# Non-local attention block: two of three query blocks turned by VectorE instead of one, key blocks contiguous, score copies of 768 columns

### What is the reference?

```python
def _L0_conv_ref(x, w1, b1, w2, b2, w3, b3, w4, b4):   # x [8, 256, 48, 48] float32
    x_theta = conv1x1(x, w1, b1)                       # 256 -> 128 channels, 2304 pixels
    x_phi = conv1x1(x, w2, b2)
    x_g = conv1x1(x, w3, b3)
    x_g = x_g.reshape(B, -1, C_MID)                    # [8, 2304, 128]: 18 consecutive pixels of a channel
    x_theta = x_theta.reshape(B, -1, C_MID)            # are 18 rows of keys
    x_phi = x_phi.reshape(B, C_MID, -1)
    att = jnp.einsum('bnc,bcm->bnm', x_theta, x_phi)   # [8, 2304, 2304]
    att = jax.nn.softmax(att, axis=-1)
    y = jnp.einsum('bnm,bmc->bnc', att, x_g)
    y = y.reshape(B, C_MID, H, W)
    x_last = conv1x1(y, w4, b4)
    return x + x_last
```

### What does the change do?

Query blocks 0 and 1 of three are transposed by VectorE, three `turn_span` of 768 columns for each, and moved by sixteen DMAs of twice the bytes; eight of them are issued by SyncE and eight by ScalarE. TensorE transposes query block 2 alone, two key blocks at a time. A key block is now 128 consecutive columns of `prob`, where it was every 18th column. So that the values stand in the same order, g is written to DRAM and read back in rows of keys. VectorE copies scores in 768 columns out of two PSUM banks. The rounding and the remainder run on pairs of key blocks.

```diff
-    SLOTS = 3
-    RING = 4
-    RES = 3
-    LAG = 3
+    DUBS = UNITS // 2
+    PAIR = 2
+    PAIRS = BLOCKS // PAIR
+    TURNED = 2
+    RING = 3
+    RES = 2
+    LAG = 4
...
-    unit_tick = [t for t, n in enumerate((2, 1, 1, 2, 1, 2, 1, 2, 1, 2, 1, 2)) for _ in range(n)]
+    unit_tick = [t for t, n in enumerate((2, 2, 2, 2, 2, 2, 1, 1, 1, 1, 1, 1)) for _ in range(n)]
...
-    QUAD_COLS = PIX // QUADS
-    QUAD_AT = {7: 0, 8: 1, 10: 2, 11: 3}
+    SPAN = BLOCKS // PARTS
+    MOVED = 2
+    TURN_AT = {4 + q * PARTS + k: (q, k) for q in range(MOVED) for k in range(PARTS)}
+    MOVE_AT = {max(TURN_AT) + 1 + r * QUADS // 2 + i: (r, QUADS // 2 + i) for r in range(QUADS) for i in range(QUADS // 2)}
...
-        quads = sb("quads", [P, QUADS, BLOCKS, QUAD])
-        pt_hi = sb("pt_hi", [P, RING, COLS], F32R)
-        pt_lo = sb("pt_lo", [P, RING, COLS], F32R)
+        quads = sb("quads", [P, MOVED, QUADS, BLOCKS, QUAD])
+        pt_hi = sb("pt_hi", [P, RING, GROUP, QUADS, PAIR, QUAD], F32R)
+        pt_lo = sb("pt_lo", [P, RING, GROUP, QUADS, PAIR, QUAD], F32R)
...
-        ps_s = ps("ps_s", [P, SLOTS, BANK])
-        ps_t = ps("ps_t", [P, SLOTS, BANK])
+        ps_s = ps("ps_s", [P, 4, BANK])
+        ps_t = ps("ps_t", [P, TURNED, BANK])
...
SyncE:
-                for k in range(QUADS):
-                    sp.wait_ge(quad_turned, QUADS * steps_before + k + 1)
-                    for r, b in [(k, b) for b in range(k + 1)] + [(r, k) for r in range(k)]:
-                        sp.dma_start(prob[b * QUAD:(b + 1) * QUAD, s % 2, 0, r * QUAD_COLS:(r + 1) * QUAD_COLS],
-                                     quads[r * QUAD:(r + 1) * QUAD, b, :, :].rearrange("p t a -> p (t a)")
+                sp.wait_ge(span_turned, MOVED * PARTS * (steps_before + 1))
+                for r in range(QUADS):
+                    for b in range(QUADS // 2):
+                        sp.dma_start(prob[b * QUAD:(b + 1) * QUAD, s % 2, 0:MOVED, r * BLOCKS * QUAD:(r + 1) * BLOCKS * QUAD],
+                                     quads[r * QUAD:(r + 1) * QUAD, :, b, :, :].rearrange("p q t a -> p q (t a)")
                                      ).then_inc(block_moved, 16)
+            def store_g(n, c, first=False):
+                sp.wait_ge(g_staged, STEPS * n + c + 1)
+                if not first:
+                    for part in range(GPARTS):
+                        sp.wait_ge(g_back[part], 16 * n)
+                sp.dma_start(bass.AP(g_rows.tensor, c * COLS, [[PIX, P], [1, COLS]]),
+                             g_stage[:, c % 2, :]).then_inc(g_out[c % 2], 16)
+            def load_g(n, part, first=False):
+                for i in range(2):
+                    sp.wait_ge(g_out[i], 16 * (STEPS // 2) * (n + 1))
+                if not first:
+                    sp.wait_ge(turned, PAIRS * STEPS * n - PAIRS + G_AT[part] // PAIR + 1)
+                cols = slice(part * COLS, (part + 1) * COLS)
+                sp.dma_start(g_lo[:, cols].bitcast(F32).rearrange("p (b m) -> p b m", b=GPART),
+                             bass.AP(g_rows.tensor, part * GPART * MID * P,
+                                     [[MID, P], [MID * P, GPART], [1, MID]])).then_inc(g_back[part], 16)
...
GpSimd:
-                    for key in block0_keys(t):
-                        nc.gpsimd.tensor_tensor(pt0(pt_lo, slot), turned_block(s, key), pt0(pt_hi, slot).bitcast(F32),
+                    if t % PAIR == 1:
+                        k = t // PAIR
+                        pool.wait_ge(hi0_ready, PAIRS * g_step + k + 1)
+                        nc.gpsimd.tensor_tensor(ring_moved(pt_lo, k), moved_pair(s, k), ring_moved(pt_hi, k).bitcast(F32),
                                                 ALU.subtract).then_inc(lo0_ready, 1)
...
TensorE:
-                    for q in range(1, GROUP):
-                        last_mm = nc.tensor.transpose(ps_t[:, t % SLOTS, (q - 1) * MID:q * MID],
-                                                      prob[:, s % 2, q, t::BLOCKS], ident[:, :])
-                    last_mm.then_inc(turned, 1)
+                    if t % PAIR == 0:
+                        k = t // PAIR
+                        if PAIRS * g_step + k >= TURNED:
+                            pe.wait_ge(lo_ready, PAIRS * g_step + k - TURNED + 1)
+                        for j in range(PAIR):
+                            last_mm = nc.tensor.transpose(ps_t[:, (PAIRS * g_step + k) % TURNED, j * MID:(j + 1) * MID],
+                                                          prob[:, s % 2, MOVED, (t + j) * MID:(t + j + 1) * MID], ident[:, :])
+                        last_mm.then_inc(turned, 1)
...
ScalarE:
+                    if t % PAIR == 0:
+                        act.wait_ge(turned, PAIRS * g_step + k + 1)
+                        nc.scalar.activation(ring_turned(pt_hi, k), turned_pair(g_step, k), ACT.Copy).then_inc(hi_ready, 1)
+                    else:
+                        if t == 1:
+                            act.wait_ge(block_moved, 16 * MOVES * (g_step + 1))
+                        nc.scalar.activation(ring_moved(pt_hi, k), moved_pair(s, k), ACT.Copy).then_inc(hi0_ready, 1)
...
+                    if t in MOVE_AT and has_next(s, last):
+                        move_square(g_step + 1, (s + 1) % STEPS, *MOVE_AT[t])
...
VectorE:
-                nc.vector.tensor_scalar(prob[:, s % 2, q, part * UNIT:(part + 1) * UNIT], ps_s[:, u % SLOTS, 0:UNIT],
+                nc.vector.tensor_scalar(prob[:, s % 2, q, part * 2 * UNIT:(part + 1) * 2 * UNIT].rearrange("p (u c) -> p u c", u=2),
+                                        ps_s[:, at:at + 2, 0:UNIT],
...
-                src = prob[:, s % 2, 0, b * QUAD_COLS:(b + 1) * QUAD_COLS].rearrange("p (e t) -> p t e", t=BLOCKS)
-                nc.vector.transpose(quads[:, b, :, :], src).then_inc(quad_turned, 1)
+                dve.wait_ge(probs_ready, GROUP * PARTS * steps_before + q * PARTS + k + 1)
+                nc.vector.transpose(quads[:, q, :, k * SPAN:(k + 1) * SPAN, :].rearrange("p b t a -> p t b a"),
+                                    prob[:, s % 2, q, k * PART:(k + 1) * PART].rearrange("p (t b e) -> p t b e", t=SPAN, b=QUADS)
+                                    ).then_inc(span_turned, 1)
```

More of the change, by code:

```diff
@@ L46, in nonlocal_block @@
     STEP_UNITS = GROUP * UNITS
-    SLOTS = 3
-    RING = 4
+    DUBS = UNITS // 2
+    STEP_DUBS = GROUP * DUBS
+    PAIR = 2
+    PAIRS = BLOCKS // PAIR
+    TURNED = 2
+    RING = 3
     XS = 3
-    RES = 3
-    LAG = 3
+    RES = 2
+    LAG = 4
     GPARTS = 6
     GPART = BLOCKS // GPARTS
-    assert GPART * MID == COLS
+    assert GPART * MID == COLS and PART == BLOCKS // PARTS * MID
     assert MID == P and PIX == BLOCKS * MID and BLOCKS == GROUP * STEPS and PIX == UNITS * UNIT
-    assert STEP_UNITS % SLOTS == 0 and BLOCKS % SLOTS == 0 and (BLOCKS * STEPS) % RING == 0
-    assert STEPS % RES == 0 and STEPS % XS == 0 and STEPS % 2 == 0 and LAG <= SLOTS < RING
+    assert UNITS % 2 == 0 and BLOCKS % PAIR == 0 and (STEP_DUBS * STEPS) % 2 == 0 and PAIRS % RING == 0
+    assert STEPS % RES == 0 and STEPS % XS == 0 and STEPS % 2 == 0 and LAG <= PAIR * (RING - 1)
     CHUNKS = {1: (0, 1), 2: (2, 3), 3: (4,), 4: (5,)}
@@ L65, in nonlocal_block @@
     T_PROJ = 12
-    unit_tick = [t for t, n in enumerate((2, 1, 1, 2, 1, 2, 1, 2, 1, 2, 1, 2)) for _ in range(n)]
+    unit_tick = [t for t, n in enumerate((2, 2, 2, 2, 2, 2, 1, 1, 1, 1, 1, 1)) for _ in range(n)]
     UNITS_AT = {t: [u for u in range(STEP_UNITS) if unit_tick[u] == t] for t in range(T_PROJ)}
+    DUBS_AT = {t: [u // 2 for u in UNITS_AT[t] if u % 2] for t in range(T_PROJ)}
     EXP_AT = {unit_tick[UNITS * (q + 1) - 1] + 1 + p: (q, p) for q in range(GROUP) for p in range(PARTS)}
@@ L174, in nonlocal_block @@
         g_ready = sem("g_ready")
+        g_out = [sem(f"g_out{i}") for i in range(2)]
+        g_back = [sem(f"g_back{i}") for i in range(GPARTS)]
         scores_copied = sem("scores_copied")
@@ L214, in bank, with banks, moved_pair, ring_moved @@
             i = FIRST_PROJ.index((c, part)) % FIRST_BANKS
[L215 to L226, removed]
+            return (ps_t[:, 0, :], ps_t[:, 1, :], ps_o, ps_y)[i][:, 0:COLS]
+        def banks(s, d):
+            return 2 * ((s + d) % 2)
+        def moved_pair(s, k):
+            return prob[:, s % 2, 0:MOVED, :].rearrange("p q (r t a) -> p q r (t a)", r=QUADS, t=BLOCKS)[
+                :, :, :, PAIR * k * QUAD:PAIR * (k + 1) * QUAD]
+        def ring_moved(tensor, k):
+            return tensor[:, k % RING, 0:MOVED, :, :, :].rearrange("p q r j a -> p q r (j a)")
+        def ring_turned(tensor, k):
+            return tensor[:, k % RING, MOVED, :, :, :].rearrange("p r j a -> p j r a")
+        def turned_pair(steps_before, k):
+            return ps_t[:, (PAIRS * steps_before + k) % TURNED, 0:PAIR * MID].rearrange("p (j r a) -> p j r a", j=PAIR, r=QUADS)
+        def ring_block(tensor, t):
+            return tensor[:, t // PAIR % RING, :, :, t % PAIR, :].rearrange("p q r a -> p (q r) a")
```

(106 more changed lines are left out.)

54 lines of the change are left out of this document (23 added, 31 removed).

### What did one profiled run look like?

One profiled execution on the slowest core, in us unless ns is written; L12 is line 12 of the kernel. 1 busy time (PEld: TensorE's weight loads), 2 busy tenths in 40 slices (PEclk: granted clock), 3 DMA queues, 4 the chain that ended last, 5 costly groups with the idle time before them and its releaser, 6 DMA issues.

```text
span 1452.9 us, 26049 instructions
## 1 busy us (share of the span) xinstructions
PE 1385.7 (95%) x8496; PEld 1342.1 (92%) x8496; DVE 1167.9 (80%) x3439; ACT 993.4 (68%) x2888; POOL 712.1 (49%) x1123
## 2 busy tenths in 40 slices
PE   7899999999999999999999999999999999999997
PEld 7799998999899998999989999999999999998996
DVE  5867898778987788777888778887788877888885
ACT  3666767667676777676767667676667766677675
POOL 3455545554545545555465544655446554463333
PEclk9899999999999999999999999999999999999999
DMA  3232223422233222322332223223332333222321
GB/s 96 63 113 77 66 57 85 121 66 68 66 101 95 66 75 70 108 77 68 83 82 86 79 74 88 77 79 85 80 85 66 88 90 81 81 57 78 85 62 59
DMA packets 78119, 115.68 MB, mean 80 GB/s; under 512 B 15264, under 2 KB 53408, under 8 KB 77984
## 3 DMA queue, kind: packets, MB, share of 16 engines
q1 hardware_dynamic: 63968, 94.69, 25.0%
q10 hardware_dynamic: 14016, 19.34, 3.7%
HBM read 38.47 MB, written 18.87 MB: 39 GB/s over the span
## 4 chain that ended last, share of the span: by engine, by line
PE 56%; DVE 40%; issue 1%; SPq 1%; DMA 1%; ACT 0%; POOL 0%; DVEq 0%; ACTq 0%
DVE prob L683 14%; DVE quads L714 13%; PE ps_t L501 8%; PE ps_s L384 8%; PE ps_s L382 7%; PE ps_s L383 7%; DVE pt_lo L705 7%; PE ps_y L382 6%; PE ps_y L384 6%; PE ps_y L383 6%; PE ps_s L390 4%; DVE y_lo L696 3%; DVE phi_hi L673 1%; PE ps_o L433 1%; SPq L254 1%
## 5 line engine op out<-in xcount | busy, mean ns | idle before, releaser
L354 POOL TENSOR_TENSOR pt_lo<-prob,pt_hi 128x128 fp32r<-128x128 f32 x864 | 398.3, 466 | 569.8 <-ACT pt_hi L635 569.6
L683 DVE TENSOR_SCALAR_CACHE_REDUCE prob<-ps_s 128x384 f32<-128x384 f32 x864 | 456.8, 549 | 161.1 <-PE ps_s L384 116.0
L630 ACT ACTIVATE pt_hi<-ps_t 128x256 fp32r<-128x256 f32 x864 | 331.8, 384 | 344.2 <-PE ps_t L501 342.8
L569 ACT ACTIVATE prob<-prob,neg_max 128x768 f32<-128x768 f32 x432 | 404.2, 936 | 52.3 <-DVE neg_max L688 52.3
L705 DVE TENSOR_TENSOR pt_lo<-ps_t,pt_hi 128x256 fp32r<-128x256 f32 x864 | 355.7, 415 | 44.8 <-ACT pt_hi L630 44.4
L501 PE MATMUL ps_t<-ident,prob 128*128 128x128 f32 x1728 | 345.1, 281 | 37.5 <-DVE pt_lo L705 37.5
L501 PEld LDWEIGHTS ps_t<-ident,prob 128*128 128x128 f32 x1728 | 317.3, 199 | 57.3 <-DVE pt_lo L705 56.1
L382 PE MATMUL ps_y<-pt_hi,g_hi 128*128 128x384 f32 x864 | 364.8, 422 | 2.9 <-ACT y_t L575 2.8
L382 PE MATMUL ps_s<-phi_hi,th_hi 128*128 128x384 f32 x864 | 301.7, 349 | 3.8 <-DVE prob L683 3.2
L384 PE MATMUL ps_s<-phi_hi,th_lo 128*128 128x384 f32 x864 | 294.3, 341 | 0.0
L384 PE MATMUL ps_y<-pt_hi,g_lo 128*128 128x384 f32 x864 | 293.5, 340 | 0.0
(11 more groups left out here) (88 smaller groups left out, 1451.0 us busy)
## 6 DMA issues: line engine op xcount, KB each, us to landing
prob<-quads SPq DMA_DIRECT2D x768, 72.0 KB, 2.0
xc<-x SPq DMA_DIRECT2D x48, 384.0 KB, 3.8
res<-x SPq DMA_DIRECT2D x48, 384.0 KB, 3.3
out<-res ACTq DMA_DIRECT2D x47, 384.0 KB, 2.8
out<-res ACTq DMA_DIRECT2D x2, 192.0 KB, 1.9
b_row<-b ACTq DMA_DIRECT2D x1, 192.0 KB, 7.4
w<-w1t ACTq DMA_DIRECT2D x1, 128.0 KB, 4.4
wf<-w2t SPq DMA_DIRECT2D x1, 128.0 KB, 4.2
```

The lines of the kernel that those rows point to most:

```text
L354: nc.gpsimd.tensor_tensor(pt0(pt_lo, slot), turned_block(s, key), pt0(pt_hi, slot).bitcast(F32), ALU.subtract).then_inc(lo0_ready, 1)
L569: nc.scalar.activation(prob[:, s % 2, q, cols], prob[:, s % 2, q, cols], ACT.Exp, bias=neg_max[:, s % 2, q:q + 1], accum_out=part_sum[:, s ...
L630: nc.scalar.activation(pt_hi[:, slot, MID:COLS], ps_t[:, t % SLOTS, 0:COLS - MID], ACT.Copy).then_inc(hi_ready, 1)
L683: nc.vector.tensor_scalar(prob[:, s % 2, q, part * UNIT:(part + 1) * UNIT], ps_s[:, u % SLOTS, 0:UNIT], 1.0, None, ALU.mult, ALU.max, accu ...
```

### How long did it take before?

| | us |
|---|---|
| median of 3 runs | 1453.73 (1453.37 to 1453.77) |
| the profiled execution | 1454.7 |
| its span | 1452.9 |
| TensorE matmuls busy | 1385.7 (95%) |
| VectorE busy | 1167.9 (80%) |
| ScalarE busy | 993.4 (68%) |
| GpSimd busy | 712.1 (49%) |
| share of the chain of waits | PE 56%, DVE 40% |

### What happened to the run time?

New time over old: 1.1069, so slower.

| | before | after |
|---|---|---|
| median of 4 runs, us | 1453.75 (1453.37 to 1455.72) | 1608.82 (1603.94 to 1616.72) |
| ratio | | 1.1069, 95% interval 1.1022 to 1.1115 |
| span of the profiled execution, us | 1452.9 | 1605.8 |
| granted TensorE clock, mean | 0.993 | 0.945 |

The account below looks back on a forecast made before the run. TensorE was taken to bound the kernel: 104 us less there and 30 to 60 us of VectorE waits vanishing, against 20 to 60 us of new waits, gave about 1350 us, 1305 to 1430 in 8 of 10 cases.

Parts of the forecast that it names:

- TensorE bounds the kernel and gets 104 us less to do: On TensorE, which sets the end: transpose pairs halve from 864 to 432 at 0.24 us each, 104 us less.
- The squares, read in contiguous runs, fall from 2.17 ns a column to near 1.05: VectorE's turns of 768 columns: contiguous runs of 32 bring them near 1.05 ns a column, 288 x 0.85 = 245 us.
- The path to a slower end: VectorE's squares stay at 2.17 ns a column: 5 us a step open, 240 us, 1500 us at worst; slower had 0.14.
- VectorE falls by 220 us: VectorE's score copies fall from 457 to 410 us, halved remainders save 178, squares stay at 245: some 220 us less.
- GpSimd's remainder takes 1.3 us: On GpSimd before the value matmul: one 512-column remainder for two blocks replaces 128-column ones, perhaps 1.3 us.
- The squares take 9 us a step, the trip of g happens, and 20 to 60 us pay for both, GpSimd and the start: New waits: 2.36 MB of squares a step at 260 GB/s, g through DRAM, GpSimd, start some 5 us longer; 20 to 60 us.
- The range: Whole kernel: 1305 to 1430 us in 8 of 10 cases; faster by over 0.2% with 0.84, slower with 0.14.

### Why was the prediction wrong?

The main cause of the 155 us is the trip of g through DRAM: with it alone left out, the kernel took 1496.3 us, 112 less. Its loads stand in SyncE's queue behind the burst of squares, and GpSimd waits for them in front of the remainders that TensorE needs: once in each of seven images a step lasts 45.9 us instead of 26.8. With the loads of g issued by GpSimd and the split six ticks later, and nothing left out, the kernel took 1502.2 us instead of 1608.8. The loads are not slow by themselves: with the trip in place and no squares transferred, that step took 28.1 us. The second cause is the burst of squares, twice the bytes and all behind the last turned square. It eats TensorE's saving and more: without the trip of g, halving the bytes alone took the kernel from 1496.3 to 1425.0 us, and leaving out all square transfers, with the later split of g, from 1567.7 to 1406.7.

Step by step:

- *TensorE bounds the kernel and gets 104 us less to do.* The size was about right: with no squares transferred, a step without projections takes 24.5 us against 26.5 before, 2.0 us for nine pairs of transposes fewer, 0.22 us a pair, or 48 x 2.0 = 96 us. But TensorE no longer bounded those steps: its idle time rose from 67 to 264 us.
- *The squares, read in contiguous runs, fall from 2.17 ns a column to near 1.05.* They fell to 1.25, 273.7 us in all where 245 were predicted. The path to a slower end that the prediction named, squares that stay at 2.17 ns, did not occur. Its sum was also off: 240 us more against 104 + 30 saved comes to 1560 us, not 1500. The Trainium skill (SBUF — State Buffer, Door 1: The DMA port swizzle) states a penalty for each access to a new line of 16 bytes; the old source stepped 72 bytes, the new one 4, and the trace agrees in direction. But length and the pattern of the output changed with it, and no run separates them.
- *VectorE falls by 220 us.* The three groups together fell by 193 us (457 + 356 + 240 before, 406 + 181 + 274 after), its busy time by 136. The saving did not reach the end: in the loop of 28.4 us described below, VectorE's turns and score copies are 11.3 us and the burst of squares 14.6.
- *GpSimd's remainder takes 1.3 us.* It takes 1.29, and with no squares transferred the steps of the last image ran at 24.5 us with it in place.
- *The squares take 9 us a step, the trip of g happens, and 20 to 60 us pay for both, GpSimd and the start.* This is the step that failed. For g the prediction gave no time of its own; the question that it did not ask was what stands in front of each load in its queue and what stands behind each wait in GpSimd's program. Left out alone, the trip gave back 112 us. The burst was seen, and that it comes after the last turned square, but only its bytes were counted: at the 180 to 225 GB/s that the trace shows in the burst it takes 2.36 MB / 205 GB/s = 11.5 us, and the last transfer lands 14.6 us after the last turned square. With the roundings, exponentials and turns of the next step behind it, it closes a loop of 28 to 29 us, longer than TensorE's 24.5. The prediction did not lay this loop beside the step; halving the burst gave back 71 us. The first copy of y came 11 us later than before, where 5 were expected of the start.
- *The range.* The predicted 1305 to 1430 us left no room for a new wait of this kind, though the diff put new waits for loads into GpSimd's and SyncE's in-order programs.

What stays open: without squares and with the later split the kernel is 47 us below before, not 96. About half of the 49 missing us is in the one step of each image in which the next g is split, which takes 28.1 us instead of 26.8 and not 2 less; the rest is mostly in the first and the fourth step of the image (31.4 and 30.5 us, 0.7 and 0.6 less than before). In one image of that kernel TensorE is busy for 30.2 of 31.4 us and 30.0 of 30.5 in the first two steps, so there it nearly sets the step; in the fourth and in the one that splits g it is busy for only 27.5 of 30.5 and 25.2 of 28.8. Which wait holds these two was not isolated. The lower clock behind the long wait is an estimated 7 x 2 = 14 us of the 112 of the trip. Squares moved in two bursts, one for each query block as it is turned, were not tried.

### What carries over to other kernels?

A transfer can cost far more by its place than by its bytes: list for every new load what stands before it in its issuing engine's program, and for every new wait what stands behind it on the waiting engine; a load of 3 us became a stop of 14 in front of matmuls that did not need it. When work is moved from the bounding engine to transfers that can only start after the last of a chain, write the loop of one step out in microseconds (last square, burst, landing, first use, next last square) and compare it with the step, not the DMA share with the span. Giving half of the issues to a second engine brought nothing here, where the DMA engines themselves were full: 1567.7 us with two engines issuing, 1564.7 with one.

### What was not expected of the hardware?

- With SyncE and ScalarE both issuing 144 KB transfers, one issue on SyncE took 0.59 us while the DMA engines were free and 1.33 to 1.44 us once they were full, and all that stood behind it in the queue waited with it. Full DMA engines alone do not do this: with SyncE issuing all sixteen, an issue took 0.60 us (median) with the DMA engines 92% busy, and with both engines issuing 72 KB transfers it took 0.59. An explanation that fits, not isolated: issues are held when they ask for more than is moved. By an estimate from these times, two engines with 144 KB each in 0.6 us ask for 490 GB/s, one engine or two with 72 KB for 245, and in the bursts looked at the DMA engines moved 180 to 262.
- While squares were moved from SBUF to SBUF, the 16 DMA engines were 96 to 99% busy at 180 to 225 GB/s, other transfers of the kernel included.
- A VectorE transpose of 32x32 squares took 1251 ns for 576 columns read with a step of 18 elements, and 963 ns for 768 columns read in contiguous runs.
